# Expert biases in the sparse stages: written into the PSUM banks instead of multiplied in

## The chip, the core and the metric

One core of one Trainium2 chip runs the whole program. The metric is the time of one execution on the device in microseconds. Engines: PE is TensorE (PEld its weight loads), DVE VectorE, ACT ScalarE, POOL GpSimd, SP SyncE; a "q" behind a name means its sequencer. PS is PSUM, eight banks of 128 x 512 fp32.

## The reference

Four decoder layers, each an attention over 256 keys and a feed-forward stage, on 8 x 256 = 2048 tokens of width 256. The change touches the feed-forward stages of layers 1 and 2, mixtures of eight experts of which each token takes two:

```python
def _L1_ffn_ref(x, Wr, W1, b1, W2, b2):          # hidden width 1024
    logits = x_flat @ Wr
    w, ind = jax.lax.top_k(logits, K)            # K = 2
    w = jax.nn.softmax(w, axis=-1)
    combine = jnp.einsum('tke,tk->te', jax.nn.one_hot(ind, E, dtype=x.dtype), w)
    def body(acc, params):
        W1e, b1e, W2e, b2e, ce = params
        h = jax.nn.gelu(x_flat @ W1e + b1e, approximate=False)
        y = h @ W2e + b2e
        return (acc + ce[:, None] * y, None)
```

Layer 2 does the same with a hidden width of 512 on tokens normalised and scaled by norm_weight. What matters here are b1e and b2e: each expert has its own row of biases for the hidden values and for the output.

## The kernel before, in words

The kernel is written by hand: one block per engine, each with its own order of instructions, held together by semaphores (`wait_ge`, `then_inc`). A layer l runs attention, then its feed-forward stage; `sparse(l)` is that stage for l in (1, 2), once in each engine's block.

**Routing and plan.** `route(l)` finds the two experts of every token, `plan(l)` (VectorE) sorts the 4096 token-expert pairs by expert and cuts them into NT = 39 tiles of 128 rows, each tile of one expert. It writes `table` (line 1960 on: row 0 the number of the weight split that the tile needs, row 1 the offset of its weights in a ring of two slots), `upto_e` (tiles up to each expert) and `is_e` (line 1963, for every tile a column that marks its expert's row). GpSimd gathers the tokens of each tile from DRAM by index (line 639).

**One tile i** goes through these steps. The products are fp32 accuracy out of three products of parts: high x high, low x high, high x low.
- a: TensorE transposes the tile (line 995), ScalarE writes the high part xh (line 1374 in layer 1, 1378 in layer 2), VectorE the low part xl (lines 1991, 1993).
- b: TensorE makes the hidden values in bank 1 + h, h < nh, nh = 2 in layer 1 and 1 in layer 2 (width 1024 and 512): first a bias product (line 1005) of `of_e` with `b1s`, which starts the accumulation, then six products (lines 1008 to 1010). ScalarE applies gelu and writes hn (line 1385). `of_e` (line 1999) is VectorE's copy of the tile's column of `is_e` over 128 columns, so that the product picks the expert's bias row; b1s and b2t hold the rows in a high and a low part, made by `split_biases` (line 1969 on).
- d: TensorE transposes hn (line 1019), ScalarE writes the high part hh (line 1390), VectorE the low part hl (line 2005).
- e: TensorE makes the output in bank 5: a product with b2t (line 1028), then 3 x 8 in layer 1 and 3 x 4 in layer 2 (lines 1031 to 1033). VectorE copies it to yo (line 2014), SP stores it.

**Orders written out by hand.** TensorE: d(i-1), b(i), a(i+1), e(i-1). ScalarE: hh of i-1, gelu of i, xh of i+1. VectorE: hl of i-1, of_e of i+1, xl of i+1, yo of i-1. So xl of i+1 has to follow gelu of i on ScalarE, and TensorE's e(i-1) and d(i) lie between b(i) and b(i+1). VectorE's of_e waits (line 1998) for the split that its tile needs, by a value loaded from `table` into a register; TensorE loads the ring offset in the same way (line 981).

**Weights.** `wslot` has two slots, filled by GpSimd's DMA queue (lines 520, 523). `split(e)` on GpSimd (line 620 on) waits until every tile of expert e-2 is done, writes whi (line 629) and wlo (line 631) of expert e; then `reload(e)` issues the load of expert e+2. After the splits of experts 2 and 3 GpSimd issues 16 and 5 late gathers. Experts 0 and 1 are split during the attention before, by ScalarE and VectorE. The biases come through SP (lines 461, 462), 512 KB and 128 KB in layer 1, ahead of the stores of the tokens.

Of the kernel before, what the change touches and what calls it, by code (L numbers as in the profile page):

```python
# [25 lines left out]
F32 = mybir.dt.float32  # L26
# [33 lines left out]
RING = 4096  # L60
W0 = KC * 9 * P + 9 * D
# [20 lines left out]
def _columns():  # L82
    at = 0
    for name, n in [("gate", 8), ("bq1", 2), ("bk1", 2), ("bq3", 2), ("bk3", 2), ("gamma_l", 2), ("gamma_h", 2),
                    ("b1_0", 9), ("norm_w", 2), ("conv_w", 24), ("conv_b", 8),
                    ("low", 1), ("low16", 1), ("expert16", 1), ("part", 1)]:
# [8 lines left out]
def build(nc, io, upto=8):  # L95

    ctx = ExitStack()
    with ctx:
# [40 lines left out]
        table = sb("table", [1, 2, NT], I32)  # L139
        upto_e = sb("upto_e", [1, 8], I32)  # L140
        is_e = sb("is_e", [P, NT], F32R)
# [68 lines left out]
        of_e = sb("of_e", [P, 4, P], F32R, fs)  # L210
# [6 lines left out]
        b1f = sb("b1f", [P, 8 * P], F32, fs)  # L217
        b1s = sb("b1s", [P, 8 * P], F32R, fs)
        b2g = sb("b2g", [P, D], F32, fs)
        b2t = sb("b2t", [P, D], F32R, fs)  # L220
# [23 lines left out]
        bh = hn[:].bitcast(F32R)  # L244
# [14 lines left out]
        def probs_at(t, h):  # L259

            return probs[:, 2 * (t % 2) + h, :] if t % 4 < 2 else probs2[:, 2 * (t % 2) + h, :]

# [44 lines left out]
        bias_v, split_hi, split_done, late_in = sem("bias_v"), sem("split_hi"), sem("split_done"), sem("late_in", 3)  # L307
# [55 lines left out]
        def _(sp):  # L363
# [34 lines left out]
            for l in lo_l:  # L398
# [54 lines left out]
                if l == 0:  # L453
                    sp.wait_ge(xo_done[0], B)
                    sp.dma_start(b2f[:], io["b2_0"]).then_inc(bias_in, 16)
# [52 lines left out]
        def _(pool):  # L508
# [41 lines left out]
            for l in lo_l:  # L550
# [121 lines left out]
        def _(pe):  # L672
# [298 lines left out]
            def sparse(l):  # L971
# [1322 lines left out]
```

## Time and profile before

| what | value |
|---|---|
| median of 3 runs | 1754.4 us (1753.94 to 1757.75) |
| the profiled execution's own time | 1754.48 us |
| its span, first to last instruction | 1752.7 us |
| mean granted TensorE clock | 0.914 |
| busy: PE, DVE, ACT, POOL | 1419.9, 1089.1, 735.7, 596.2 us |
| chain that ended last, by engine | PE 62%, DVE 19%, DMA 7%, issue 5%, ACT 3%, POOL 3% |
| sparse stage of layer 1, of layer 2 | about 616 to 928 us, about 1199 to 1370 us |

The times of rows are microseconds from the span's start. In a timeline a row gives start, duration, engine, line, operation, output and inputs, shapes, how many were merged, and in brackets the idle time ahead of it with what ended it. Products overlap in TensorE's pipeline: a row's duration is not its share of the time, the distance from one start to the next is. A granted clock of 1.00 is 2.4 GHz.

### The profile page before, as it was taken

The numbers are of one execution on the slowest core, as the hardware profiler recorded it, in microseconds if no ns is written. First come the engines' busy times: TensorE is split into PE (matmuls) and PEld (weight loads), VectorE is DVE, ScalarE is ACT, GpSimd is POOL, SyncE is SP. The second block draws the span as 40 slices with busy tenths as digits, with TensorE's granted clock in tenths as the row PEclk, the third lists the DMA queues.
The fourth block names the chain that finished last, engine by engine and source line by source line (L and its number), as shares of the span: only waits on it lengthen the run. The fifth ranks groups of instructions, "written<-read, shape, count | busy, mean of one in ns | idle before, by whom it ended". The sixth has DMA issues, their size and how long they took to land.

```text
span 1752.7 us, 29427 instructions
## 1 busy us (share of the span) xinstructions
PE 1419.9 (81%) x9854; PEld 1012.8 (58%) x9880; DVE 1089.1 (62%) x2375; ACT 735.7 (42%) x1458; POOL 596.2 (34%) x648
## 2 busy tenths in 40 slices
PE   1499949997999499997997599946999866996875
PEld 1255538874565278886895356625888533554433
DVE  6266662245885735554535588585655566868697
ACT  2155543422786133332331178622434223871342
POOL 4463240012540036656305454003762543521000
PEclk9999969998999689998999789976999986998988
DMA  8997220049981322442114999022461496930001
GB/s 272 226 167 90 31 76 1 1 146 217 120 101 49 114 64 65 145 147 72 36 55 149 230 140 118 26 81 67 132 194 66 152 236 116 129 39 1 0 13 36
DMA packets 142237, 180.58 MB, mean 103 GB/s; under 512 B 21576, under 2 KB 110158, under 8 KB 142096
## 3 DMA queue, kind: packets, MB, share of 16 engines
q0 software_dynamic: 77472, 94.96, 31.8%
q1 hardware_dynamic: 64656, 84.16, 14.7%
q8 instruction: 69, 1.13, 0.3%
q14 instruction: 40, 0.33, 0.1%
HBM read 120.32 MB, written 50.07 MB: 97 GB/s over the span
## 4 chain that ended last, share of the span: by engine, by line
PE 62%; DVE 19%; DMA 7%; issue 5%; ACT 3%; POOL 3%; SPq 1%; DVEq 0%; another core or an unknown queue 0%; POOLq 0%; ACTq 0%
PE PS L853 7%; PE PS L793 7%; DVE nm L1714 3%; PE PS L828 3%; PE PS L893 3%; PE PS L1033 3%; PE PS L1031 3%; PE PS L1032 3%; PE PS L1009 3%; PE PS L1008 3%; PE PS L1010 3%; PE PS L1019 2%; DMA stack<-qk_parts 2%; DVE xng L1588 2%; PE PS L1005 2%
## 5 line engine op out<-in xcount | busy, mean ns | idle before, releaser
L1714 DVE TENSOR_REDUCE nm<-PS 128x2 f32<-128x512 f32 x512 | 336.0, 680 | 129.8 <-PE PS L793 53.8
L793 PE MATMUL PS<-stack 48*128 48x256 f32 x1024 | 141.5, 357 | 81.5 <-DVE nm L1714 39.0
L793 PEld LDWEIGHTS PS<-stack 48*128 48x128 f32 x1024 | 85.2, 205 | 167.5 <-DVE nm L1714 86.7
L548 POOL DMA_DIRECT2D stack<-mt x128 | 71.1, 556 | 325.2 <-ACT mt L1299 325.0
L1290 ACT ACTIVATE probs<-PS 128x512 f32<-128x512 f32 x256 | 139.0, 594 | 54.5 <-PE PS L836 30.8
L1290 ACT ACTIVATE xng<-PS 128x512 f32<-128x512 f32 x256 | 139.0, 595 | 46.2 <-PE PS L836 29.3
L1385 ACT ACTIVATE hn<-PS 128x512 f32<-128x512 f32 x117 | 70.2, 600 | 148.9 <-PE PS L1010 148.9
L1031 PE MATMUL PS<-whi,hh 128*128 x468 | 132.2, 282 | 0.0
L1032 PE MATMUL PS<-whi,hl 128*128 x468 | 132.2, 282 | 0.0
L1033 PE MATMUL PS<-wlo,hh 128*128 x468 | 132.1, 282 | 0.0
L1390 ACT ACTIVATE hh<-PS 128x512 fp32r<-128x512 f32 x117 | 65.9, 597 | 152.5 <-PE PS L1019 152.5
L828 PE MATMUL PS<-stack 49*128 49x256 f32 x1024 | 112.2, 297 | 4.3 <-ACT xng L1290 1.4
L629 POOL TENSOR_TENSOR whi<-wslot,zero 128x4096 fp32r<-128x4096 f32 (+1 forms) x12 | 63.7, 5310 | 143.6 <-PE PS L1033 143.6
L1999 DVE CAST of_e<-is_e 128x128 fp32r (+1 forms) x78 | 91.2, 1170 | 26.9 <-POOL wlo L631 16.0
L666 POOL DMA_INDIRECT wslot<-ys_sorted,pos x64 | 61.8, 965 | 122.3 <-DMA ys_sorted<-yo 59.7
L2005 DVE TENSOR_TENSOR hl<-PS,hh 128x512 fp32r<-128x512 f32 x117 | 77.1, 687 | 41.2 <-ACT hh L1390 41.2
L1009 PE MATMUL PS<-whi,xl 128*128 x234 | 94.4, 403 | 0.0
L1008 PE MATMUL PS<-whi,xh 128*128 x234 | 94.2, 403 | 0.0
L1010 PE MATMUL PS<-wlo,xh 128*128 x234 | 94.1, 402 | 0.0
L685 PE MATMUL PS<-ident,xng 128*128 128x128 f32 x192 | 34.9, 345 | 70.2 <-DVE xng L1588 56.8
L828 PEld LDWEIGHTS PS<-stack 49*128 49x128 f32 x1024 | 84.0, 195 | 13.1 <-issue 10.2
L1031 PEld LDWEIGHTS PS<-whi,hh 128*128 128x128 f32 x468 | 89.5, 191 | 0.0
(297 smaller groups left out, 3403.7 us busy)
## 6 DMA issues: line engine op xcount, KB each, us to landing
stack<-qk_parts POOLq DMA_DIRECT2D x128, 256.0 KB, 4.2
qk_parts<-stack SPq DMA_DIRECT2D x32, 512.0 KB, 5.0
qk_parts<-q_parts SPq DMA_DIRECT2D x32, 512.0 KB, 8.3
stack<-qk_parts POOLq DMA_DIRECT2D x128, 128.0 KB, 3.7
wslot<-W_dram POOLq DMA_DIRECT2D x16, 1024.0 KB, 7.3
ys_sorted<-yo SPq DMA_DIRECT2D x78, 128.0 KB
wide<-ctxT_dram SPq DMA_DIRECT2D x16, 512.0 KB, 6.9
wslot<-W_dram POOLq DMA_DIRECT2D x16, 512.0 KB, 5.4
```

Of the source, the lines that this page charges most:

```text
L793: mm = pe.matmul(PS[:, (2 * t + h) % 3, qt * S:(qt + 1) * S], q[rows, qt * P:(qt + 1) * P], kk[rows], start=(l > 0 or qt == 0), stop=(l > ...
L828: mm = pe.matmul(PS[:, 3 + (2 * t + h) % 3, kt * S:(kt + 1) * S], kk[rows, kt * P:(kt + 1) * P], q[rows], start=(l > 0 or kt == 0), stop=( ...
L853: mm = pe.matmul(PS[32 * strip:32 * strip + 32, 6, 0:S], vpad[:, 2 * b + kt, (DH + 1) * head:(DH + 1) * head + 32], probs_at(t, h)[:, kt * ...
L1008: pe.matmul(PS[:, 1 + h, :], xh[:, p, c, :], hi[:, w], start=False, stop=False)
L1009: pe.matmul(PS[:, 1 + h, :], xl[:, p, c, :], hi[:, w], start=False, stop=False)
L1010: mm = pe.matmul(PS[:, 1 + h, :], xh[:, p, c, :], lo[:, w], start=False, stop=(c == KC - 1))
L1031: pe.matmul(o, hh[:, j, :], hi[:, w], start=False, stop=False)
L1032: pe.matmul(o, hl[:, j, :], hi[:, w], start=False, stop=False)
L1033: mm = pe.matmul(o, hh[:, j, :], lo[:, w], start=False, stop=(j == nj - 1))
L1290: nc.scalar.activation(probs_at(t, h), PS[:, 3 + (2 * t + h) % 3, :], ACT.Exp, scale=SCALE).then_inc(exp_done, 1)
L1714: nc.vector.tensor_reduce(nm[:, j % 2, at:at + 2], PS[:, (2 * t + h) % 3, :].rearrange("p (q n) -> p q n", q=2), AX.X, ALU.max, negate=Tru ...
L1999: nc.vector.tensor_copy(of_e[:, q, :], is_e[:, ds(i, 1)].bitcast(F32).broadcast_to([P, P])).then_inc(e_done, 1)
```

## The change

The bias products are gone. `bb` holds, for two experts, one 128-partition copy of the rows of b2 and b1 (256 + 1024 or 256 + 512 values in every partition), loaded per expert by GpSimd's queue from a DRAM array in which each row stands 128 times: the first two after the attention, those of expert e between whi and wlo of `split(e)`, whose wlo now waits for the transfer. ScalarE copies the b1 row into bank 1 + h and VectorE the b2 row into bank 5 (`pre`), and the products add to them (start=False throughout; three products prime the banks' accumulation once per layer). The wait for the split moves from VectorE to ScalarE, and both engines load an offset from a third row of `table`. `is_e`, `of_e`, b1s, b2t and `split_biases` go; b2_0's load of layer 0 counts on another semaphore. The order on ScalarE becomes hh of i-1, gelu of i, pre of i+1, xh of i+1, on VectorE hl of i-1, xl of i+1, yo of i-1, pre of i.

```diff
         def biases(l, e):
+            return bb[:, e % 2 * BIAS:e % 2 * BIAS + D + NJ[l] * P]
@@ SP, layers 1 and 2
                     sp.wait_ge(xo_done[l], B)
-                    sp.dma_start(b1f[:, 0:NJ[l] * P], io[f"b1_{l}"]).then_inc(bias_in, 16)
-                    sp.dma_start(b2g[:], io[f"b2_{l}"]).then_inc(bias_in, 16)
@@ GpSimd
+                    def load_biases(e):
+                        nc.gpsimd.dma_start(biases(l, e), io[f"b_{l}"][e * P:(e + 1) * P, :]).then_inc(bias_in, 16)
                         nc.gpsimd.tensor_tensor(wh, w, zero[:].broadcast_to([P, n]), ALU.add).then_inc(split_hi, 1)
+                        load_biases(e)
                         pool.wait_ge(split_hi, SPLITS * (l - 1) + 2 * CUTS + e - 1)
+                        pool.wait_ge(bias_in, 16 * (EXPERTS * (l - 1) + e + 1))
                         nc.gpsimd.tensor_tensor(wl, w, wh.bitcast(F32), ALU.subtract).then_inc(split_done, 1)
...
+                    pool.wait_ge(xo_done[l], B)
+                    for e in range(2):
+                        load_biases(e)
                     for e in range(2):
                         reload(e)
@@ TensorE
                 def b(i, q, off):
                     pe.wait_ge(xl_done, n0 + i + 1)
-                    pe.wait_ge(e_done, n0 + i + 1)
                     for h in range(nh):
-                        if not (isinstance(i, int) and n0 + i == 0):
-                            pe.wait_ge(gelu_done, h0 + nh * i - nh + h + 1 if not (isinstance(i, int) and i == 0) else h0)
-                        pe.matmul(PS[:, 1 + h, :], of_e[:, q, :], b1s[:, h * 512:(h + 1) * 512], start=True, stop=False)
+                        pe.wait_ge(pre_done, h0 + nh * i + h + 1)
...
                 def e(i, q, off):
                     pe.wait_ge(hl_done, h0 + nh * i + nh)
-                    if not (isinstance(i, int) and n0 + i == 0):
-                        pe.wait_ge(yo_done, n0 + i)
+                    pe.wait_ge(e_done, n0 + i + 1)
                     o = PS[:, 5, 0:D]
-                    pe.matmul(o, of_e[:, q, :], b2t[:], start=True, stop=False)
...
+                for bank in (1, 2, 5):
+                    pe.matmul(PS[:, bank, :], in_row[:, 0, :], in_row[:, 0:4, :].rearrange("p j n -> p (j n)"), start=True, stop=True)
                 pe.wait_ge(hot_done, 2 * l)
@@ ScalarE
+                def pre(i):
+                    off = act.value_load(table[0:1, 2, ds(i, 1)], min_val=0, max_val=BIAS)
+                    act.wait_ge(split_done, act.value_load(table[0:1, 0, ds(i, 1)], min_val=1, max_val=2 * EXPERTS))
+                    for h in range(nh):
+                        if not (isinstance(i, int) and i == 0):
+                            act.wait_ge(gelu_done, h0 + nh * i - nh + h + 1)
+                        nc.scalar.activation(PS[:, 1 + h, :], bb[:, ds(off + (D + h * 512), 512)], ACT.Identity).then_inc(pre_done, 1)
...
                         d(i - 1)
                         b(i)
+                        pre(i + 1)
                         a(i + 1, q)
@@ VectorE: plan, then sparse
-                ts(upto_e[:], upto[0:1], 1.0 + (NT + 1) * (l - 1), None, ALU.add)
-                ts(is_e[:], of, col("expert16"), None, ALU.is_equal).then_inc(tables, 1)
+                ts(table[0:1, 2, :], odd[0:1], float(BIAS), None, ALU.mult)
+                ts(upto_e[:], upto[0:1], 1.0 + (NT + 1) * (l - 1), None, ALU.add).then_inc(tables, 1)
...
-                def b(i, q):
-                    dve.wait_ge(split_done, dve.value_load(table[0:1, 0, ds(i, 1)], min_val=1, max_val=2 * EXPERTS))
-                    nc.vector.tensor_copy(of_e[:, q, :], is_e[:, ds(i, 1)].bitcast(F32).broadcast_to([P, P])).then_inc(e_done, 1)
+                def pre(i):
+                    off = dve.value_load(table[0:1, 2, ds(i, 1)], min_val=0, max_val=BIAS)
+                    if not (isinstance(i, int) and n0 + i == 0):
+                        dve.wait_ge(yo_done, n0 + i)
+                    nc.vector.tensor_copy(PS[:, 5, 0:D], bb[:, ds(off, D)]).then_inc(e_done, 1)
...
                         d(i - 1)
-                        b(i + 1, q)
-                        a(i + 1, q % 2)
-                        e(i - 1, q % 2, 2 * k + q // 2 + 2)
+                        a(i + 1, q)
+                        e(i - 1, q, k + 2)
+                        pre(i)
...
-                    split_biases(l)
                     route(l)
```

## Rows read from the trace of the kernel before

**Rows 1.** Window of layer 2: us, busy of PE, PEld, DVE, ACT, POOL, PEclk, DMA, GB/s.

```profile
1280.00:1330.00 50.00, 45.98 (x303) 40.10 (x301) 29.75 (x58) 19.93 (x47) 29.05 (x12) 1.00 0.44 157
```

**Rows 2.** Timeline of one tile in layer 1: start, us, engine, line, operation, tiles.

```profile
771.03 0.39 PE L1005 MATMUL PS<-b1s,of_e 128*128 128x512 f32 x1
...
771.26 0.40 PE L1008 MATMUL PS<-whi,xh 128*128 x1
...
772.74 0.19 PEld L1028 LDWEIGHTS PS<-b2t,of_e 128*128 128x128 f32 x1
...
772.83 0.60 ACT L1385 ACTIVATE hn<-PS 128x512 f32<-128x512 f32 x1 [1.00 <-PE PS L1010]
772.85 0.19 PEld L1031 LDWEIGHTS PS<-whi,hh 128*128 128x128 f32 x1
...
773.74 0.49 DVE L1991 TENSOR_TENSOR xl<-PS,xh 128x128 fp32r<-128x128 f32 x2 [2.39 <-ACT xh L1374]
...
776.60 0.19 PEld L1005 LDWEIGHTS PS<-b1s,of_e 128*128 128x128 f32 x1
```

**Rows 3.** Timeline of one tile in layer 2.

```profile
1288.48 0.40 PE L1008 MATMUL PS<-whi,xh 128*128 x1
...
1290.07 0.60 ACT L1385 ACTIVATE hn<-PS 128x512 f32<-128x512 f32 x1 [1.12 <-PE PS L1010]
...
1290.56 0.62 ACT L1378 ACTIVATE xh<-PS,cols 128x128 fp32r<-128x128 f32 x2
...
1291.22 0.61 DVE L1993 SCALAR_TENSOR_TENSOR xl<-PS,cols,xh 128x128 fp32r<-128x128 f32 x2 [1.05 <-ACT xh L1378]
```

**Rows 4.** Timeline of layer 1 around one split; then hl by its source line (ns min/median/max).

```profile
752.38 9.02 POOL L631 TENSOR_TENSOR wlo<-wslot,whi 128x4096 fp32r<-128x4096 f32 x1
...
754.91 6.58 DVE L1999 CAST of_e<-is_e 128x128 fp32r x1
...
761.41 0.48 DVE L1991 TENSOR_TENSOR xl<-PS,xh 128x128 fp32r<-128x128 f32 x2
...
762.03 0.49 PE L1005 MATMUL PS<-b1s,of_e 128*128 128x512 f32 x1 [1.35 <-DVE xl L1991]
...
L2005 DVE TENSOR_TENSOR hl<-PS,hh x117: 670/691/694, 625.7 to 1367.1; 128x512 fp32r<-128x512 f32 x117
```

**Rows 5.** TensorE's waits in the window of layer 1's sparse stage: us, times, longest.

```profile
PE PS L1005 <- DVE xl L1991: 16.4, 7, 8.7
```

**Rows 6.** VectorE's timeline around its register loads; then line 1998 in the second window.

```profile
617.81 0.49 DVE L1991 TENSOR_TENSOR xl<-PS,xh 128x128 fp32r<-128x128 f32 x2
618.45 0.23 DVE L1999 CAST of_e<-is_e 128x128 fp32r<-128x128 f32 x1 [0.15 <-issue]
...
1343.64 0.69 DVE L2005 TENSOR_TENSOR hl<-PS,hh 128x512 fp32r<-128x512 f32 x1 [0.54 <-ACT hh L1390]
1344.66 0.23 DVE L1999 CAST of_e<-is_e 128x128 fp32r x1 [0.33 <-issue]
...
L1998 DVEq TENSOR_LOAD <-table x1: 492/492/492, 1343.7 to 1343.7; - x1
```

**Rows 7.** VectorE's timeline of layer 2: first and last of 39 yo copies.

```profile
1212.15 0.42 DVE L2014 COPY yo<-PS 128x256 f32<-128x256 f32 x1 [0.47 <-PE PS L1033]
...
1369.67 0.42 DVE L2014 COPY yo<-PS 128x256 f32<-128x256 f32 x1 [1.90 <-PE PS L1033]
```

**Rows 8.** GpSimd's timeline of layer 1: starts of the first three splits.

```profile
669.12 7.01 POOL L629 TENSOR_TENSOR whi<-wslot,zero 128x4096 fp32r<-128x4096 f32 x1 [36.24 <-PE PS L1033]
...
714.50 7.01 POOL L629 TENSOR_TENSOR whi<-wslot,zero 128x4096 fp32r<-128x4096 f32 x1 [7.65 <-PE PS L1033]
...
745.29 7.01 POOL L629 TENSOR_TENSOR whi<-wslot,zero 128x4096 fp32r<-128x4096 f32 x1 [6.75 <-PE PS L1033]
```

**Rows 9.** DMA issues by form: count, KB each, median us to landing.

```profile
wslot<-W_dram POOLq DMA_DIRECT2D x16, 1024.0 KB, 7.3
...
wslot<-W_dram POOLq DMA_DIRECT2D x16, 512.0 KB, 5.4
```

More of the change, by code:

```diff
@@ L60 @@
 RING = 4096
+BIAS = D + 8 * P
 W0 = KC * 9 * P + 9 * D
@@ L85, in _columns @@
                     ("b1_0", 9), ("norm_w", 2), ("conv_w", 24), ("conv_b", 8),
-                    ("low", 1), ("low16", 1), ("expert16", 1), ("part", 1)]:
+                    ("low", 1), ("part", 1)]:
         COLS[name] = (at, n)
@@ L138, in build @@
         tile_e = sb("tile_e", [P, 3, NT])
-        table = sb("table", [1, 2, NT], I32)
+        table = sb("table", [1, 3, NT], I32)
         upto_e = sb("upto_e", [1, 8], I32)
-        is_e = sb("is_e", [P, NT], F32R)
         iotas = sb("iotas", [P, P])
@@ L209, in build @@
         rs.close()
-        of_e = sb("of_e", [P, 4, P], F32R, fs)
         xg = sb("xg", [P, 2, D], F32, fs)
@@ L1000, in b @@
                     pe.wait_ge(xl_done, n0 + i + 1)
[L1001 removed]
                     for h in range(nh):
[L1003 to L1005 removed]
+                        pe.wait_ge(pre_done, h0 + nh * i + h + 1)
                         for c in range(KC):
                             w = ds(off + (c * nj * P + h * 512), 512)
[L1008 to L1010 removed]
+                            add = lambda x, w: pe.matmul(PS[:, 1 + h, :], x[:, p, c, :], w, start=False, stop=True, skip_group_check=True)
+                            add(xh, hi[:, w])
+                            add(xl, hi[:, w])
+                            mm = add(xh, lo[:, w])
                         mm.then_inc(hid_mm, 1)
@@ L1024, in e @@
                     pe.wait_ge(hl_done, h0 + nh * i + nh)
-                    if not (isinstance(i, int) and n0 + i == 0):
-                        pe.wait_ge(yo_done, n0 + i)
+                    pe.wait_ge(e_done, n0 + i + 1)
                     o = PS[:, 5, 0:D]
-                    pe.matmul(o, of_e[:, q, :], b2t[:], start=True, stop=False)
+                    add = lambda x, w: pe.matmul(o, x, w, start=False, stop=True, skip_group_check=True)
                     for j in range(nj):
                         w = ds(off + (KC * nj * P + j * D), D)
-                        pe.matmul(o, hh[:, j, :], hi[:, w], start=False, stop=False)
-                        pe.matmul(o, hl[:, j, :], hi[:, w], start=False, stop=False)
-                        mm = pe.matmul(o, hh[:, j, :], lo[:, w], start=False, stop=(j == nj - 1))
+                        add(hh[:, j, :], hi[:, w])
+                        add(hl[:, j, :], hi[:, w])
+                        mm = add(hh[:, j, :], lo[:, w])
                     mm.then_inc(tiles_done, 1)
@@ L1392, in sparse @@
                 a(0, 0)
+                act.wait_ge(idx_mm, 2 * l)
+                act.wait_ge(tables, l)
+                act.wait_ge(bias_in, 16 * (EXPERTS * (l - 1) + 2))
+                pre(0)
                 b(0)
+                pre(1)
                 a(1, 1)
@@ L1408, in sparse @@
                         b(i)
+                        pre(i + 1)
                         a(i + 1, q)
@@ L2015, in sparse @@
                 dve.wait_ge(tables, l)
-                b(0, 0)
+                dve.wait_ge(bias_in, 16 * (EXPERTS * (l - 1) + 2))
                 a(0, 0)
-                b(1, 1)
+                pre(0)
                 a(1, 1)
@@ L2023, in turn @@
                     if i + 1 < NT:
-                        b(i + 1, (i + 1) % 4)
                         a(i + 1, (i + 1) % 2)
                     e(i - 1, (i - 1) % 2, (i - 1) // 2 + 1)
+                    if i < NT:
+                        pre(i)
                 turn(1)
                 turn(2)
-                n = (NT - 4) // 4
+                n = (NT - 4) // 2
                 with dve.Fori(0, n) as k:
-                    for q in range(4):
-                        i = 4 * k + q + 3
+                    for q in range(2):
+                        i = 2 * k + q + 3
                         d(i - 1)
-                        b(i + 1, q)
-                        a(i + 1, q % 2)
-                        e(i - 1, q % 2, 2 * k + q // 2 + 2)
-                for i in range(4 * n + 3, NT + 1):
+                        a(i + 1, q)
+                        e(i - 1, q, k + 2)
+                        pre(i)
+                for i in range(2 * n + 3, NT + 1):
                     turn(i)
@@ L2250, in layout @@
         np.where(np.arange(P) == 1, -1.0, 0.0).astype(np.float32).reshape(P, 1),
-        np.where(np.arange(P) // 8 == 1, -1.0, 0.0).astype(np.float32).reshape(P, 1),
-        (np.arange(P) % 8).astype(np.float32).reshape(P, 1),
         np.arange(P, dtype=np.float32).reshape(P, 1),
```

34 lines of the change are left out of this document (9 added, 25 removed).

## The prediction

> **What bounds the kernel now.** I read the profile's page first: TensorE has the largest busy time and the largest share of the chain of waits. The change touches only the two sparse stages (layers 1 and 2, 39 tiles each), so I then read, inside them, the stretches by window, the timeline of one tile in each layer, the waits of TensorE and the instructions of the sequencers. A window of layer 2 shows TensorE busy for 45.98 of 50 us at the full granted clock of 1.00, that is 2.4 GHz [rows 1]. In layer 1 one tile takes 7.30 us (from the real products the reader can lay out two bias products of 0.23, twelve hidden products of 0.23, a transpose pair, a b2 product of 0.12, 24 output products of 0.12 and eight transposes of 0.87 in all) and TensorE never pauses: xl is ready at 774.23, the next tile's first product starts at 776.60 [rows 2]. Layer 1 is bound by TensorE, with 2.4 us to spare on the chain gelu, xh, xl. In layer 2 the same chain is nearly as long as the work: gelu starts 1.59 after the first real product, xh 0.49 after gelu, xl 0.66 after xh and lasts 0.61 [rows 3]; with 0.14 from xl to the next product (761.89 to 762.03 [rows 4]) and the bias product's 0.23 that is 3.72 us for a tile whose work on TensorE is about 3.9 (half of 7.30, plus half of the transpose pair and of the b2 product, which are not halved). Whatever is put into that chain in layer 2 is paid.
>
> **Part 1, products removed.** Per tile of layer 1 two bias products and one b2 product: 2 x 0.23 (771.03 to 771.26) + 0.12 (772.74 to 772.85) = 0.58 us [rows 2]. All lie on the path in layer 1: 39 x 0.58 = -22.6 us, and the period becomes 6.72. In layer 2 it is 0.35 per tile, which the chain below swallows.
>
> **Part 2, of_e removed.** VectorE's cast of_e (normally 0.23 us) takes 6.58 when it starts during GpSimd's wlo, ends with it, and xl comes behind it: TensorE idles 1.35 us [rows 4]. TensorE's waits for xl in layer 1 sum to 16.4 us in 7, the longest 8.7 [rows 5]; the longest is a late split (part 4) and about 0.4 is the start, so these stalls are worth -7.3 us. The new VectorE copy reads SBUF and writes a PSUM bank, which no row shows. The nearest rows by operation are the stalled casts, the nearest by operands is hl, which also has one operand in each memory: 117 of them, those beside GpSimd's splits among them, last at most 694 ns [rows 4]. I take no stall, the operands being the nearer likeness; the other end is a rival. The Trainium skill says the same (VectorE: DVE Perf Modes, "Why PSUM operands drop a tier"; SBUF, "Who interferes with whom"): a PSUM operand excludes the two-port mode, and only that mode or two SBUF inputs contend with GpSimd. By it this unknown is 0 and not the rival's price; the trace agrees as far as hl goes.
>
> **Part 3, the ScalarE writes.** Between gelu of tile i and xh of tile i+1 ScalarE now does two register loads (offset, split number), a wait and one (layer 2) or two (layer 1) 128x512 writes. A write costs the 0.5 by which consecutive activations of this size follow each other [rows 3]; gelu reads and writes one memory each, so the direction is my assumption (0.45 to 0.65). For a register load the nearest rows are VectorE's: hl starts at 1343.64, its successor's TENSOR_LOAD starts at 1343.7, lasts 0.49, and the cast starts at 1344.66, 1.02 after hl; a shorter case is 0.64 (617.81 to 618.45) [rows 6]. The load starts only when the instruction ahead of it has started, so the sequencer does not run ahead past the semaphore wait. Two loads: 1.28 to 2.04; I take 1.5, nearer to the low end, because the second shares the queue's start-up.
> Layer 2: 1.59 + 1.5 + 0.5 + 0.66 + 0.61 + 0.14 = 5.0 us per tile. Before, yo of the first tile starts at 1212.15 and of the last at 1369.67, 157.5 us for 38 periods [rows 7]. After: 190.0, so +32.5. The bounds of the load give 4.78 to 5.54 per tile, -8.4 to +20.5.
> Layer 1: gelu's start to xl's was 0.91 (772.83 to 773.74), of which 0.49 is gelu; with 1.5 and two writes it is 1.5 + 1.0 + 0.42 = 2.92, then xl 0.49 and 0.14: the next product can start 3.55 after gelu. TensorE is free for it 776.60 - 0.12 - 772.83 = 3.65 after gelu [rows 2]. Cost 0, with 0.1 to spare; that cover is gone at the upper bound (+0.4 per tile, some +13 us). Fill: tile 1 has no output products to hide the chain, +1.8 in layer 1 (1.5 + 1.0 less the two bias products' 0.46 and 0.2 of the planner), +2.0 in layer 2.
> VectorE's new copy needs one load behind yo and ends some 1.4 after yo's start; hl then ends before TensorE comes to the output products (0.87 + 2.76 + 0.3 after the last ones). Hidden in both layers; the cover is the hidden products.
>
> **Part 4, the bias loads on GpSimd.** Split of one expert in layer 1 is whi 7.01 + wlo 9.02 + gaps = 16.1 us [rows 4, 8]. Now wlo waits for a 640 KB load issued after whi: 512 KB take 5.4 us to land and 1024 KB take 7.3 on this queue [rows 9], so 5.9, and the split is 22.1. Behind that wait stand wlo, the gathers and the reloads; ScalarE waits for wlo at the tile's pre, with xh behind it. A split starts with the end of expert e-2 and is needed 0.87 + (n-1) x period later, less what follows it, for an expert e-1 of n tiles. Before: with n = 2 16.1 - (0.87 + 7.30 - 0.63) = 8.6, which is the 8.7 seen. After, what follows is pre, pre, xh, xl: 2.05. n = 2: 22.1 - (0.87 + 6.72 - 2.05) = 16.6. Expert 2 has four tiles ((745.29 - 714.50) / 7.3), and GpSimd was free only 7.65 before its split: (714.50 - 7.65 - 669.12) + 6.0 = 43.7 against 6 x 6.72 = 40.3 for the six tiles, 3.4 late [rows 8], then 3.4 + 22.1 - (0.87 + 3 x 6.72 - 2.05) = 6.5. Together 23.1 against 8.7: +14.4 us. After the 8.7 gap TensorE ran at half clock for a while, worth about 2 us there; one gap more, +2.1. With landing at 4.2 or 7.3 the waits are some 5 less or 5 more. In layer 2 half the elements make a split of about 13; at 5.0 us per tile only an expert of three tiles waits, +4 (0 to 4).
> The two first bias loads stand ahead of both reloads and now hold them until the attention's end; split 2 starts 50 us and more after that, so 0. SP loses two issues ahead of the token stores, VectorE the bias splits: both lie beside the router's chain on TensorE and ScalarE, 0. The three priming products lie in the pause before the late index products, 0. In the planner is_e goes and a one-partition row comes: -0.2 per layer.
>
> **Sum.** Layer 1: -22.6 - 7.3 + 14.4 + 2.1 + 1.8 - 0.2 = -11.8. Layer 2: +32.5 + 4 + 2.0 - 0.2 = +38.3. Total +26.5. The profiled execution took 1754.5 us (span 1752.7), the median of the three runs is 1754.4; so **1781 us**, slower.
>
> **Rivals.**
> A, faster: sequencers run ahead. If ScalarE's loads ran while gelu waits for its semaphore, pre would only wait for gelu's end (0.65): layer 2 has 1.59 + 0.65 + 0.5 + 0.66 + 0.61 + 0.14 = 4.15, 157.7 for 38, as now; and if GpSimd issued the bias load beside whi, its 5.9 would lie under whi's 7.0, and the n = 2 wait would be 10.7. Layer 1: -22.6 - 7.3 + 2.0 + 0.3 = -27.6; layer 2: +2.6; 1729.5 us. It decides where two loads cost under 0.65. Against it: TENSOR_LOAD starts with hl and not before [rows 6]. The Trainium skill's Perfetto Trace Analysis, section "DVE / Act Engine Instruction", has it this way: the sequencer pushes an instruction with its wait into a queue and goes on to fetch. By that rule the loads are hidden; the trace here disagrees. Chance 0.08.
> A', only the loads are hidden, not the bias transfer: layer 2 keeps its period, but at 4.15 per tile its splits of 13 us make several experts wait, +9; layer 1 -11.8; about 1753. Chance 0.08.
> B: the VectorE copy is stalled by GpSimd as of_e was. Two stalls per split in layer 1, 6.6 at most for wlo and some 4.7 for whi, less 0.5 of slack each: 10 x 6 = 60, and 10 in layer 2: about 1850. It stands ahead of hl on VectorE, which TensorE needs. Chance 0.06.
> C: TensorE's clock falls in layer 2, since it is idle 1.4 of 5 us: in the chain 1.59 would grow towards 3. Before, at 92% busy, it was 1.00 [rows 1]. Up to +30 within the main case's upper part.
>
> **Numbers.** The forecast has 0.78. Its own range is 1765 to 1813 (loads 1.28 to 2.04 in both layers, landing 4.2 to 7.3). With A' the range is 1752 to 1813, leaving out A, B and tails, about 2 in 10. A measurement of this kernel tells 0.2% (3.5 us) from no change: faster 0.11 (A and part of A'), same 0.04, slower 0.85.
>
> **What would show it.** Layer 2: yo to yo 5.0 us, TensorE idle 1.4 per tile before L1008's first product, released by xl; TENSOR_LOADs on ScalarE's queue directly behind gelu's start. Layer 1: 6.7 us per tile, no stalled VectorE copy, wlo some 6 us after whi, one wait near 16 and one near 6. The forecast is wrong if ScalarE's pre starts 0.65 after gelu, or if layer 2's period stays under 4.3.

## The result, and the profile after

| kernel | median us | ratio to the kernel before, 95% interval | layer 1 us | layer 2 us |
|---|---|---|---|---|
| before | 1755.5 | | 294.6 | 157.5 |
| after | 1782.9 | 1.0157 [1.0141, 1.0173] | 281.5 | 195.5 |

Slower by 27.4 us; forecast were 26.5. The last two columns, used for every kernel below, are the distance from the first to the last of the 39 yo copies of a sparse stage in the profiled execution. A period is the distance from one yo copy to the next, so they hold 38 periods; the usual period is the one that most tiles take. For layer 2 before it is [rows 7]; the others, from VectorE's timelines, first of the kernel before in layer 1:

```profile
632.53 0.42 DVE L2014 COPY yo<-PS 128x256 f32<-128x256 f32 x1 [1.81 <-PE PS L1033]
...
927.12 0.42 DVE L2014 COPY yo<-PS 128x256 f32<-128x256 f32 x1 [3.34 <-PE PS L1033]
```

and of the kernel after, both layers:

```profile
636.23 0.42 DVE L2024 COPY yo<-PS 128x256 f32<-128x256 f32 x1
...
917.72 0.42 DVE L2024 COPY yo<-PS 128x256 f32<-128x256 f32 x1 [3.31 <-PE PS L1030]
...
1207.97 0.41 DVE L2024 COPY yo<-PS 128x256 f32<-128x256 f32 x1
...
1403.52 0.42 DVE L2024 COPY yo<-PS 128x256 f32<-128x256 f32 x1 [3.09 <-PE PS L1030]
```

Layer 1 gained 13.1 us, layer 2 lost 38.0. The profiled execution took 1787.4 us, 4.5 above its median and 32.9 above the profiled execution of the kernel before. Of these 32.9 us, 24.9 lie in the two columns and 8 outside: the first yo is 3.7 later, and from the last yo of layer 1 to the first of layer 2 it takes 5.2 longer (917.72 to 1207.97 against 927.12 to 1212.15). Part of this is the start of the two stages, which the columns don't hold. From the planner's last instruction (616.19 and 1198.99 before, 618.35 and 1192.75 after) to the first yo it takes 17.9 instead of 16.3 us in layer 1 and 15.2 instead of 13.2 in layer 2, 1.5 and 2.1 more. The rest was not traced to the change.

Windows of the kernel after (columns as in [rows 1]): a stretch of layer 1, the stretch of layer 2 of [rows 1], then two behind layer 1's longest wait:

```profile
640.00:720.00 80.00, 80.00 (x549) 73.32 (x548) 29.73 (x72) 44.40 (x84) 40.91 (x23) 1.00 0.30 95
...
1280.00:1330.00 50.00, 37.55 (x220) 31.99 (x221) 18.37 (x47) 20.42 (x45) 25.10 (x15) 0.93 0.55 177
...
798.90:803.30 4.40, 4.38 (x10) 3.47 (x11) 1.79 (x4) 0.80 (x2) 0.00 (x0) 0.50 0.98 354
803.50:807.50 4.00, 4.00 (x34) 3.86 (x34) 0.62 (x3) 2.02 (x4) 0.36 (x1) 1.00 0.44 167
```

In layer 1 TensorE is still busy without a break; in layer 2 it fell from 45.98 to 37.55 of 50 us. The 0.93 of that window is 1.00 up to 1322.1 and 0.50 for most of what follows: this is behind one wait for a split, and the products there are 0.43 apart, those of the tile below 0.23:

```profile
1323.34 0.63 PE L1010 MATMUL PS<-whi,xl 128*128 x1
1323.76 0.63 PE L1010 MATMUL PS<-wlo,xh 128*128 x1
```

One tile of layer 2, by the timelines of ScalarE, VectorE and TensorE; between them the register reads on ScalarE's sequencer (lines 1387 and 1388 in the stretch 1290 to 1296: ns min/median/max, start):

```profile
1290.41 0.49 PE L1010 MATMUL PS<-whi,xh 128*128 x1 [1.40 <-DVE xl L2001]
...
1292.10 0.60 ACT L1397 ACTIVATE hn<-PS 128x512 f32<-128x512 f32 x1 [2.08 <-PE PS L1010]
...
L1387 ACTq TENSOR_LOAD <-table x1: 274/274/274, 1292.2 to 1292.2; - x1
...
L1388 ACTq TENSOR_LOAD <-table x1: 282/282/282, 1292.8 to 1292.8; - x1
...
1293.49 0.60 ACT L1392 ACTIVATE PS<-bb 128x512 f32 x1 [0.79 <-ACT hn L1397]
1294.02 0.61 ACT L1381 ACTIVATE xh<-PS,cols 128x128 fp32r<-128x128 f32 x2
...
1294.67 0.61 DVE L2001 SCALAR_TENSOR_TENSOR xl<-PS,cols,xh 128x128 fp32r<-128x128 f32 x2 [3.01 <-ACT xh L1381]
...
1295.51 0.49 PE L1010 MATMUL PS<-whi,xh 128*128 x1 [0.62 <-DVE xl L2001]
```

Product to gelu 1.69, gelu to write 1.39, write to xh 0.53, xh to xl 0.65, xl to the next product 0.84: 5.10 us. Against [rows 3] the 1.39 + 0.53 stand where 0.49 stood. The first read starts 0.1 behind gelu's start, and so it is in every tile of ScalarE's loop in both layers (0.08 us).

TensorE's waits for xl, in layer 1 (against [rows 5]) and in layer 2:

```profile
PE PS L1010 <- DVE xl L1999: 23.0, 4, 14.8
...
PE PS L1010 <- DVE xl L2001: 47.3, 37, 3.2
```

Of the 23.0 us in layer 1, 2.0 are the start of the stage (1.0 before) and 21.0 are three waits for a split: 3.8, 14.8 and 2.4.

GpSimd's timeline of the first split in layer 1 and of the one that the longest wait waited for:

```profile
669.95 7.01 POOL L629 TENSOR_TENSOR whi<-wslot,zero 128x4096 fp32r<-128x4096 f32 x1 [34.85 <-PE PS L1030]
676.92 0.59 POOL L621 DMA_DIRECT2D bb<-b_dram  x1
681.91 9.04 POOL L633 TENSOR_TENSOR wlo<-wslot,whi 128x4096 fp32r<-128x4096 f32 x1 [4.41 <-DMA bb<-b_dram]
...
776.64 7.00 POOL L629 TENSOR_TENSOR whi<-wslot,zero 128x4096 fp32r<-128x4096 f32 x1 [10.61 <-PE PS L1030]
783.60 0.56 POOL L621 DMA_DIRECT2D bb<-b_dram  x1
787.70 8.80 POOL L633 TENSOR_TENSOR wlo<-wslot,whi 128x4096 fp32r<-128x4096 f32 x1 [3.54 <-DMA bb<-b_dram]
```

wlo starts 5.0 and 4.1 us behind the issue. Last, VectorE's new copy by its source line (ns min/median/max):

```profile
L2009 DVE COPY PS<-bb x78: 427/428/429, 621.2 to 1399.4; 128x256 f32 x78
```

Not one of the 78 is held up, though six splits per layer run beside them.

### The profile page after: what moved, and what is told of

It reads as the page before. It is cut to its first block, busy times and chain, and to the rows that moved or that the text cites. A ratio compares the mean times of both kernels' runs of the same rounds, so it can differ in the third digit from the quotient of the medians.

```text
span 1785.5 us, 30051 instructions
## 1 busy us (share of the span) xinstructions
PE 1401.4 (78%) x9663; PEld 988.4 (55%) x9691; DVE 1021.7 (57%) x2367; ACT 800.6 (45%) x1576; POOL 604.5 (34%) x664
## 4 chain that ended last, share of the span: by engine, by line
PE 54%; DVE 18%; DMA 7%; POOL 6%; issue 6%; ACT 4%; ACTq 2%; SPq 1%; DVEq 1%; another core or an unknown queue 0%; POOLq 0%
PE PS L1010 8%; PE PS L858 7%; PE PS L798 7%; PE PS L1030 5%; DVE nm L1733 3%; PE PS L833 3%; PE PS L898 3%; POOL wlo L633 2%; POOL whi L629 2%; PE PS L808 2%; DVE amx L2167 2%; DVE xng L1607 2%; PE PS L841 1%; DMA stack<-qk_parts 1%; DMA bb<-b_dram 1%
## 5 line engine op out<-in xcount | busy, mean ns | idle before, releaser
L798 PE MATMUL PS<-stack 48*128 48x256 f32 x1024 | 142.4, 359 | 79.6 <-DVE nm L1733 38.6
L1010 PE MATMUL PS<-whi,xh 128*128 x234 | 104.0, 445 | 75.1 <-DVE xl L2001 47.3
L1030 PE MATMUL PS<-whi,hh 128*128 x468 | 139.9, 299 | 3.6 <-DVE hl L2015 3.6
L1999 DVE TENSOR_TENSOR xl<-PS,xh 128x128 fp32r<-128x128 f32 x78 | 19.1, 286 | 182.2 <-ACT xh L1377 182.2
L1392 ACT ACTIVATE PS<-bb 128x512 f32 x117 | 67.2, 596 | 87.6 <-ACT hn L1397 57.4
L1010 PEld LDWEIGHTS PS<-whi,xh 128*128 128x128 f32 x234 | 46.3, 198 | 92.8 <-issue 85.4
L633 POOL TENSOR_TENSOR wlo<-wslot,whi 128x4096 fp32r<-128x4096 f32 (+1 forms) x12 | 81.5, 6789 | 43.2 <-DMA bb<-b_dram 43.2
L2001 DVE SCALAR_TENSOR_TENSOR xl<-PS,cols,xh 128x128 fp32r<-128x128 f32 x78 | 23.8, 346 | 122.0 <-ACT xh L1381 122.0
```

The costliest lines, as they stand in the source:

```text
L798: mm = pe.matmul(PS[:, (2 * t + h) % 3, qt * S:(qt + 1) * S], q[rows, qt * P:(qt + 1) * P], kk[rows], start=(l > 0 or qt == 0), stop=(l > ...
L1010: add = lambda x, w: pe.matmul(PS[:, 1 + h, :], x[:, p, c, :], w, start=False, stop=True, skip_group_check=True)
L1030: add = lambda x, w: pe.matmul(o, x, w, start=False, stop=True, skip_group_check=True)
L1392: nc.scalar.activation(PS[:, 1 + h, :], bb[:, ds(off + (D + h * 512), 512)], ACT.Identity).then_inc(pre_done, 1)
```

## The experiments

The theory: in layer 2 each microsecond that ScalarE's queue spends between gelu and xh is paid, reads and write alike; in layer 1 the time is TensorE's, plus split waits lengthened by the bias transfer. The rivals: the reads are hidden and the write or the clock costs; the gain in layer 1 came from the stalls alone. Unless it is said otherwise, an edit is made to the kernel after. A ratio is to the kernel before, timed beside each run (its median lay between 1755.2 and 1757.6 us).

**1. ScalarE's reads ahead of its wait for gelu.** `look` holds the two value_loads of `pre`.

```diff
                         d(i - 1)
+                        regs = look(i + 1)
                         b(i)
-                        pre(i + 1)
+                        pre(i + 1, regs)
                         a(i + 1, q)
```

> ScalarE reads the two registers of tile i+1 ahead of its wait for gelu(i) instead of behind it; nothing else moves. My theory (the reads stand in the chain gelu, reads, bias write, xh, xl, product): the second sparse stage's period falls from 5.1 us by the 1.39 us from gelu's start to the write less the 0.60 us that gelu itself runs, to about 4.3 us, 38 times 0.8 = 30 us less, about 1753 us in all; the first stage keeps its 6.7 us. Rival 1 (the reads are hidden in the queue anyway, and the write on ScalarE or the fallen clock is the price): no change, 1783. Rival 2 (the chain through VectorE's reads takes over): a period of 4.6 or more, a gain under 20 us.

Measured: 1772.1 us, 1.0104 [1.0076, 1.0131]; layer 1 284.9, layer 2 180.6. ScalarE's timeline in layer 2:

```profile
1287.37 0.60 ACT L1402 ACTIVATE hn<-PS 128x512 f32<-128x512 f32 x1 [1.46 <-PE PS L1010]
1288.15 0.60 ACT L1397 ACTIVATE PS<-bb 128x512 f32 x1 [0.18 <-ACT hn L1402]
```

The reads ran behind hh, under the products (hh starts at 1285.31, the first TENSOR_LOAD at 1285.39), and the write starts 0.78 behind gelu's start instead of 1.39. It is not 0.60, since the write waits for gelu's end by semaphore, 0.18 more. The usual period is 4.5 where 4.3 was expected, and 38 x 0.6 = 23 us would have gone; 15 did, and the whole time fell by 10.8 instead of 30, a miss. The rest came back in two places, periods of 10.0 and 8.2 us around splits. So the reads are a cost (rival 1 falls). The gain is as small as rival 2 has it, but not for its reason: the chain of the result's section with 0.78 for 1.39 is 4.49 us, so nothing of VectorE's is needed to fill the period. Layer 1 is 3.4 longer, its long periods 12.0 and 10.4 instead of 10.9 and 9.4; why was not followed up.

**2. xh ahead of the write.**

```diff
-                        pre(i + 1)
                         a(i + 1, q)
+                        pre(i + 1)
```

> ScalarE makes xh of tile i+1 first and writes the bias behind it; the reads stay with the write. My theory: xh leaves the reads' chain and xl (0.65 us) runs beside the reads; the chain is then gelu 0.60, reads 1.4, write 0.60, product: the second stage's period about 4.5 us, 38 times 0.6 = 23 us less, about 1760 us. Rival (the order on ScalarE is indifferent, since all of it is ScalarE's own time): no change, 1783.

Measured: 1762.3 us, 1.0037 [1.0016, 1.0058]; layer 1 280.2, layer 2 174.8. The gain was expected at 23 and is 20.6, but not as I had put it. ScalarE's timeline:

```profile
1289.46 0.60 ACT L1397 ACTIVATE hn<-PS 128x512 f32<-128x512 f32 x1 [1.45 <-PE PS L1010]
1289.96 0.62 ACT L1381 ACTIVATE xh<-PS,cols 128x128 fp32r<-128x128 f32 x2
1291.07 0.60 ACT L1392 ACTIVATE PS<-bb 128x512 f32 x1 [0.49 <-issue]
...
1293.98 0.62 ACT L1381 ACTIVATE xh<-PS,cols 128x128 fp32r<-128x128 f32 x2
1299.26 0.60 ACT L1392 ACTIVATE PS<-bb 128x512 f32 x1 [4.66 <-POOL wlo L633]
```

xh starts 0.50 behind gelu and the write 1.11 behind xh, not 0.60 and 1.4; the usual period is 4.0, by which 38 x 1.1 = 42 us would have gone. Half of it came back, most in three periods of 8.3, 10.7 and 8.7 us, in which the write waits for wlo. That the total came out near the forecast is luck: a larger gain less a return that was not forecast.

**3. Both edits.**

> Both edits: reads ahead of gelu's wait, and xh ahead of the write. My theory: ScalarE adds to the chain only what runs beside xl, so that the second stage falls to TensorE's own time, 3.7 to 3.9 us a tile, 46 us less or more, 1730 to 1740 us, below the 1755 of the kernel before, for the first stage keeps its gain of 13 us. Rival (something else that came with the change, the write into the product's bank or TensorE's lower granted clock, holds the second stage above the 4.1 us of the kernel before): 1755 or more.

Measured: 1758.7 us, 1.0020 [1.0007, 1.0033]; layer 1 278.4, layer 2 172.4. A miss by some 20 us. The usual period is 3.9 as expected, 148 us for 38; the other 24 us are of two kinds. Sixteen stand in four long periods (7.1, 6.5, 8.4, 9.8). The other eight stand in every fourth period (5.1 to 5.2, one pass of TensorE's loop of four tiles), where TensorE stops twice without a wait that the profile shows:

```profile
PE PS L1022 <- issue: 4.9, 8, 0.9
...
PE PS L1010 <- issue: 3.1, 8, 0.4
```

For the four long ones, GpSimd's groups of the stage and one split:

```profile
L633 POOL TENSOR_TENSOR wlo<-wslot,whi 128x2048 fp32r<-128x2048 f32 x6 | 27.3, 4555 | 21.9 <-DMA bb<-b_dram 21.9
...
1271.18 0.77 POOL L517 DMA_DIRECT2D wslot<-W_dram  x1
1271.92 0.84 POOL L520 DMA_DIRECT2D wslot<-W_dram  x1
1272.73 3.66 POOL L629 TENSOR_TENSOR whi<-wslot,zero 128x2048 fp32r<-128x2048 f32 x1
1276.28 0.61 POOL L621 DMA_DIRECT2D bb<-b_dram  x1
1282.79 4.54 POOL L633 TENSOR_TENSOR wlo<-wslot,whi 128x2048 fp32r<-128x2048 f32 x1 [5.90 <-DMA bb<-b_dram]
```

GpSimd stood 21.9 us before its six low parts. At 5.1 us a tile that was covered but for 3.1 us; at 3.9 it is not: TensorE waits 9.9 us in three tiles for ScalarE's write, which waits for wlo, and 2.6 once for the tokens of a tile. Behind two of these waits its granted clock is 0.50, for 3.4 and 6.8 us.

**4. The write twice in layer 2.**

```diff
+                        if nh == 1:
+                            nc.scalar.activation(PS[:, 6, :], bb[:, ds(off + (D + h * 512), 512)], ACT.Identity)
                         nc.scalar.activation(PS[:, 1 + h, :], bb[:, ds(off + (D + h * 512), 512)], ACT.Identity).then_inc(pre_done, 1)
```

> In the second sparse stage ScalarE writes the bias once more, 128x512 into a bank that nobody reads, ahead of the write that counts. My theory: each microsecond on ScalarE between gelu and xh goes into the period: 38 times 0.60 us = 23 us more, about 1806 us, and the period 5.7 us. Rival (the price is the reads, and the writes overlap with them or with TensorE): under 8 us more. The first stage is untouched and keeps its time.

Measured: 1809.5 us, 1.0317 [1.0294, 1.0340]; layer 1 281.6, layer 2 216.5. A write costs 21.0 / 38 = 0.55 us a tile; the usual period went from 5.09 to 5.62, 0.53. Eleven stretches of the stage have a granted clock of 0.50 here, against one in the kernel after, and the mean over the stage is 0.91 instead of 0.98: several periods of 6.0 to 6.9 us hold them, so a little of the 21.0 is the clock.

**5. The reads alone, put into the kernel before.**

```diff
                         d(i - 1)
                         b(i)
+                        look(i + 1)
                         a(i + 1, q)
```

Here `look` reads rows 1 and 0 of `table`, the ring offset and the split's number (ScalarE waits once per layer for the tables, ahead of its first read).

> The kernel BEFORE the change with two register reads on ScalarE between gelu(i) and xh(i+1), and nothing else of the change; the values are not used. My theory (the reads hold the queue from gelu's start): xh starts 1.39 us behind gelu's start instead of 0.49, the second stage's chain grows from 3.58 to 4.48 us and its period from 3.8 to about 4.5, some 25 us in that stage; the first stage, where ScalarE has slack, keeps its time; about 1779 us. Rival (reads in this place cost nothing without the waits and the write that follow them in the changed kernel): 1755.

Measured: 1771.8 us, 1.0098 [1.0079, 1.0118]; layer 1 294.6 (unchanged), layer 2 175.1. TensorE's waits of that stage:

```profile
PE PS L1005 <- DVE xl L2001: 19.4, 36, 1.4
```

The reads cost 17.6 us where I expected 25. The chain came out right (a usual period of 4.6), but the kernel before has many periods above its usual 3.8 (4.7 to 5.1), and a longer chain hides these. With the write's price the sum is 17.6 + 21.0 = 38.6, beside a loss of 38.0 in layer 2. The agreement is in part luck. The chain of this kernel still holds the bias product (0.3 us a tile, 1296.11 to 1296.44), which the kernel after doesn't have, and the 38.0 hold 3.1 us of a split wait. What the two runs show is that reads and write each cost a large part of the loss.

**6. The bias rows fetched beside the high part.**

```diff
-                        nc.gpsimd.tensor_tensor(wh, w, zero[:].broadcast_to([P, n]), ALU.add).then_inc(split_hi, 1)
+                        nc.gpsimd.tensor_tensor(wh[:, 0:D], w[:, 0:D], zero[:].broadcast_to([P, D]), ALU.add)
                         load_biases(e)
+                        nc.gpsimd.tensor_tensor(wh[:, D:], w[:, D:], zero[:].broadcast_to([P, n - D]), ALU.add).then_inc(split_hi, 1)
```

> The changed kernel with that one edit on GpSimd alone (bias rows fetched after the first 128x256 piece of the high part). My theory: the first stage's periods of 10.9 and 8.1, 21.8 and 8.7, 9.4 and 8.2 us lose 3.5 to 6 us each, about 14 us in all, the second stage's 6.9 and 6.4 go too, some 3 us: 1766 us. Rival (the wait moves to the high part, which starts as late as before, or the transfer beside it makes GpSimd slower): no more than 4 us.

Measured: 1768.7 us, 1.0066 [1.0042, 1.0090]; layer 1 267.7, layer 2 192.2: 13.8 and 3.3 us less. TensorE's waits in layer 1:

```profile
PE PS L1011 <- DVE xl L2000: 13.6, 2, 11.5
```

The longest, behind the expert with two tiles, fell from 14.8 to 11.5, and the waits of the four-tile experts are gone (3.8 and 2.4). The waits fell by 9.4 us and the column by 13.8: most of the other 4.4 is the half clock behind the waits that are gone, in the periods of 8.1 and 8.2 us that followed them.

**7. Edits 3 and 6 together.**

> The kernel with reads ahead of gelu's wait and xh ahead of the write, and in each split the bias rows are fetched after a first 128x256 piece of the high part instead of after all of it, so that they land beside the high part. My theory (in the kernel with both edits the 24 us that the second stage keeps over 38 periods of 3.9 us, and the first stage's 11.1, 24.4 and 8.6 us periods, come from splits that wait 3.5 to 6.5 us for their bias rows): the first stage loses 4.4 + 6 + 2 = 12 us, the second 15 to 20 us; about 1730 us, 25 below the kernel before. Rival (these periods are the weights' reload, or what GpSimd and the DMA queues do anyway): less than 8 us off, 1751 or more.

Measured: 1737.2 us, 0.9896 [0.9868, 0.9924]; layer 1 266.9, layer 2 164.5. This beats the kernel before by 18.7 us. Layer 1 gave 11.5 as expected, layer 2 only 7.9. The passes of TensorE's loop still cost 8 us there, and one split of layer 2 had kept its wait:

```profile
1258.49 0.84 POOL L520 DMA_DIRECT2D wslot<-W_dram  x1
1259.31 0.67 POOL L629 TENSOR_TENSOR whi<-wslot,zero 128x256 fp32r<-128x256 f32 x1
1259.87 0.61 POOL L621 DMA_DIRECT2D bb<-b_dram  x1
1260.45 3.23 POOL L631 TENSOR_TENSOR whi<-wslot,zero 128x1792 fp32r<-128x1792 f32 x1
1270.24 4.54 POOL L634 TENSOR_TENSOR wlo<-wslot,whi 128x2048 fp32r<-128x2048 f32 x1 [6.56 <-DMA bb<-b_dram]
```

This wait is not all of the two long periods beside it (8.4 and 5.9 us). TensorE first waited for the tokens of a tile, up to 1270.17, and then 1.8 us for ScalarE's write behind wlo:

```profile
PE PS L1001 <- DMA xg<-xng: 3.5, 1, 3.5
```

So both the bias rows and the tokens were late while the weights came in.

**8. Weights behind the bias rows.** To number 7:

```diff
                         load_biases(e)
+                        if e == 3:
+                            reload(2)
...
-                        reload(e)
+                        if e != 2:
+                            reload(e)
```

> The fastest version so far (1737.2 us) with the transfers of one expert in another order: the weights of expert 4 are sent for behind the bias rows of expert 3 instead of 1.5 us ahead of them. In that version's second stage this split's low part waited 6.56 us for its bias rows (1263.68 to 1270.24), and two tiles took 8.4 and 5.9 us instead of 3.9; other bias rows of the stage waited 0.1 to 2.3 us. My theory (they queue behind the weights' 1 MB): the wait falls by 4 to 5 us, the second stage from 164.5 to about 160 us, about 1732 us in all; the first stage keeps its time. Rival (the time is the transfer's own or that of the gathers ahead of it): within 2 us of 1737.

Measured: 1737.4 us, 0.9876 [0.9853, 0.9899]; layer 1 267.4, layer 2 163.1. A miss, and its first cause is mine: the wait of 6.56 us belongs to the split of expert 4, behind the weights of expert 5, and the edit turned round the pair before it. GpSimd's timeline, expert 3 and expert 4:

```profile
1246.11 3.27 POOL L633 TENSOR_TENSOR whi<-wslot,zero 128x1792 fp32r<-128x1792 f32 x1
1249.46 4.59 POOL L636 TENSOR_TENSOR wlo<-wslot,whi 128x2048 fp32r<-128x2048 f32 x1
...
1273.42 4.54 POOL L636 TENSOR_TENSOR wlo<-wslot,whi 128x2048 fp32r<-128x2048 f32 x1 [7.22 <-DMA bb<-b_dram]
```

Where the order was turned, the rows landed 3.9 us behind their issue instead of 6.0, and the wait went from 2.31 us (1246.92 in number 7) to none; where it was not, 7.22 are left. That the rows wait behind the weights is borne out for the one split; that the same edit frees expert 4's was not tried. The stage gained only 1.4 us by the edit (163.1 against 164.5), and TensorE waits for tokens twice in it, 1.5 and 1.8 us.

**9. A copy like of_e put back.** Its value is not used.

```diff
                         d(i - 1)
+                        nc.vector.tensor_copy(spare[:, q], iotas[:, 0:1].broadcast_to([P, P]))
                         a(i + 1, q)
```

> The changed kernel with a copy as the one that the change removed put back in its place on VectorE, between hl and xl: one column broadcast to 128x128, float32 to float32r, SBUF to SBUF, into a tile that nobody reads. My theory (in the kernel before this copy was held up by GpSimd's low-part splits, which cost the first stage 7.3 us in periods of 9.1 us): it is held up again, up to 6.6 us for one, and the first stage's periods of about 8.5 to 9 us are back, 5 to 10 us more, 1790 us; the second stage gains at most 2 us. Rival (the copy was cheap and the 9.1-us periods came from something else that the change took away, the wait for the split in VectorE's queue): no change, 1783.

Measured: 1784.9 us, 1.0155 [1.0126, 1.0183]; layer 1 280.9, layer 2 196.6. No change where 5 to 10 us were expected, a miss, and yet the stalls are there: of layer 1's 37 copies eleven take 4.5 to 6.0 us (the expectation of number 10 says ten) instead of 0.22. Where they cost (periods of 7.3 to 8.8), the long periods of 10.9 and 8.1 us of the kernel after are gone.

**10. The same with the early bias rows (on number 6).**

> The kernel with the early bias rows (1768.7 us) and the SBUF-to-SBUF copy of VectorE put back between hl and xl. With the bias waits in place that copy cost nothing in all though ten of the first stage's were held up 4.5 to 6.0 us. Theory now: the stalls' cost was taken out of the split waits, since a tile that is late waits less for its expert; with most of these waits gone it shows, 4 to 10 us more in the first stage, about 1775 us. Rival (a stall of 4.5 us fits between hl and xl without cost, whatever the waits do): within 3 us of 1768.7.

Measured: 1786.2 us, 1.0167 [1.0149, 1.0185]; layer 1 287.5, layer 2 191.8. Layer 1 grew by 19.8 us, twice the upper end of what I expected. VectorE's and GpSimd's timelines around the first split:

```profile
668.96 6.61 POOL L632 TENSOR_TENSOR whi<-wslot,zero 128x3840 fp32r<-128x3840 f32 x1
675.65 8.99 POOL L635 TENSOR_TENSOR wlo<-wslot,whi 128x4096 fp32r<-128x4096 f32 x1
...
670.24 5.43 DVE L2022 CAST spare<-iotas 128x128 fp32r<-128x128 f32 x1
...
678.06 6.67 DVE L2022 CAST spare<-iotas 128x128 fp32r<-128x128 f32 x1
684.64 0.48 DVE L2001 TENSOR_TENSOR xl<-PS,xh 128x128 fp32r<-128x128 f32 x2
```

Each copy ends with GpSimd's instruction, and xl stands behind it; the two periods are 8.1 and 9.1 instead of 6.7, and so it is in four more splits, some 3.7 us each. With the bias wait between whi and wlo GpSimd pauses some 4 us: in number 9's first split one copy was held for 4.66 us, to the end of the high part, and the next, in the pause, took 0.22.

**11. Three products a tile made twice** (their terms count twice).

```diff
+                        pe.matmul(PS[:, 1 + h, :], xl[:, p, 0, :], hi[:, ds(off + h * 512, 512)], start=False, stop=True, skip_group_check=True)
...
+                    add(hl[:, 0, :], hi[:, ds(off + KC * nj * P, D)])
```

> The changed kernel with as many products as before: in each bank of hidden units and in the output bank one product of the tile is made a second time (its term counts twice). My theory (the first stage is TensorE's own time at 1.00 of its clock): 39 x (2 x 0.23 + 0.12) = 22.6 us more there, its period back from 6.7 to 7.3 us; in the second stage the 0.23 us of the extra hidden product lies in the chain, 38 x 0.23 = 9 us more; about 1814 us. Rival (the first stage's shorter period came from the stalls or from the smaller number of waits of TensorE): less than 10 us more in the first stage.

Measured: 1806.8 us, 1.0299 [1.0266, 1.0332]; layer 1 293.5, layer 2 201.2: 12.0 and 5.7 more, where 22.6 and 9 were expected. The usual period of layer 1 is back at 7.3, but the long ones shrank (10.9 to 8.4, 9.4 to 8.2), TensorE's waits for xl there from 23.0 to 17.5 us.

**12. The same with the early bias rows (on number 6).**

> The kernel with the early bias rows (1768.7 us) and the three repeated products per tile. With the bias waits in place they cost the first stage 12 us instead of the 22.6 that their length gives, while its undisturbed period rose by the full 0.6 us. Theory now: the rest was taken out of the split waits; with most of them gone the first stage grows by 18 to 22 us, the second by 6 to 9: about 1795 us. Rival (the repeated products are partly hidden for another reason): again about 12 us in the first stage, 1787 us or less.

Measured: 1804.7 us, 1.0267 [1.0250, 1.0284]; layer 1 288.9, layer 2 199.5. Against number 6 layer 1 has 21.2 us more, of 22.6 by the products' length. The waits had taken the rest in number 11. The whole time is 36.0 above number 6's, 10 more than expected, and the columns hold 28.5 of it (21.2 and 7.3); the first yo is 5.0 later too, and what lies behind the last 5.0 longer, in parts that the edit hardly touches. So the columns are the measure here, not the whole time.

## Why the prediction was right, point by point

**Bounds now.** Right in both layers: layer 1 TensorE, layer 2 the chain with little to spare. Two reads put into the chain of the kernel before cost 17.6 us (number 5), a second write in the kernel after 21.0 (number 4).

**Part 1.** The period of layer 1 is 6.7 (forecast 6.72), and the three products are worth 21.2 of the 22.6 us where few waits stand beside them. Beside the waits they were worth 12.0.

**Part 2.** The copy into PSUM is never held up (427 to 429 ns), so rival B falls, while a copy from SBUF to SBUF is held for up to 6.67 us in number 10. This is what the Trainium skill says of a PSUM operand (VectorE: DVE Perf Modes, "Why PSUM operands drop a tier"; SBUF — State Buffer, "Who interferes with whom"); these two rows agree with it. The size, -7.3, fits the kernel before, where five splits stall of_e. Five periods are 9.1 instead of 7.3, each followed by one 0.3 shorter, 7.5 us; a sixth of 9.1, behind the wait of 8.7, is the half clock and no stall. The five waits themselves are 1.33 to 1.35 us, 6.7 together: in [rows 5] the start is 1.0 and not the 0.4 that I took off. It is no price of the copy as such: the same copy costs 0 in number 9 and 19.8 us in number 10.

**Part 3.** Write 0.5 forecast, 0.53 seen, 0.55 by number 4. Two reads 1.5 forecast, 1.39 seen. A read starts only when the instruction ahead has started, as I had it from VectorE's row [rows 6]; that decides against rivals A and A'. Number 1 confirms it from the other side: behind an earlier instruction the reads are out of the chain. The Trainium skill's Perfetto Trace Analysis ("DVE / Act Engine Instruction") lets the sequencer go on once the waiting instruction is queued; the rows of ScalarE's reads, 0.1 behind gelu's start and never ahead of it, disagree. The chain was forecast at 5.0 and is 5.10: the first product to gelu is 1.69 instead of 1.59 and xl to the product 0.84 instead of 0.75. In layer 1 the 0.1 of cover held. The starts were forecast at +1.8 and +2.0 and are +1.5 and +2.1, from the planner's end to the first yo. The columns leave them out, so layer 2's +38.0 must be set against 32.5 + 4 = 36.5 of the forecast; with its start the stage is +40.1 against +38.3. Layer 1 is -13.1 in its column, -11.6 with its start, against -11.8. The upper bound of the loads in layer 1 has a slip: 0.54 above 1.5 less the 0.1 of cover is 0.44 a tile, some 17 us and not 13; it did not come to bear.

**Part 4.** Mechanism right, sizes off, against each other. In layer 1 the bias rows landed 4.0 to 4.9 us behind their issue, not 5.9, and wlo started 4.1 to 5.1 behind it; the long gap was 14.8, not 16.6, expert 2's 3.8, not 6.5; a third, of the last split, was not in the sum (2.4). Together the split waits are 21.0 against 23.1 forecast, 12.3 more than the 8.7 of before where I had 14.4; that they came so close is luck, one wait left out and two taken too long. The half clock was forecast behind one gap more, +2.1. Behind the long gap both kernels have it (the row with the granted clock 0.50: ten products 0.43 apart, 799.51, 799.94, instead of 0.23, 2.0 us), so that one adds nothing. New is the half clock behind the two short waits, in the periods of 8.1 and 8.2 us: 1.4 and 1.5 above the usual one, 2.9. Layer 2's splits were forecast at +4: two periods of 6.9 and 6.4, 3.1 more.

**Rival C.** It fell for the usual tile: although TensorE is idle in each, the granted clock is 1.00 from 1210 to 1320, and the products of the tile shown follow each other by 0.23 (1290.98, 1291.21). It holds in one place of layer 2. Behind the split's wait of 3.2 us, from 1322.1 to 1328.9, the granted clock is 0.50, the half level of 1.2 GHz, and the tile there takes 6.4 instead of 5.1 us: 1.3 of the 38.0. How near this kernel stands to more of it number 4 shows, with eleven such stretches where each tile waits 0.5 us longer.

**What the steps did not say.** The sum treats products, stalls and split waits as if each had its own price. The sum held; I had worked out each wait at the new period, which I take for the reason, and the errors of part 4 and of the chain, some 1 to 3 us each, went both ways. That the total is within 0.9 us is luck, for the terms are not so near. Taken one by one they don't add up: numbers 9 and 11 against 10 and 12.

## What to carry to other kernels

A register read on an engine's queue does not run ahead of the wait in front of it: put it where the engine has just started something long and has time left, not between two steps of the chain; and write first what another engine waits for. Where a stage waits for something that takes a fixed time from a fixed event, work removed from the stage comes back in part as wait, and here also as half clock behind the wait, so shorten both: here neither ScalarE's order (1758.7) nor the transfer (1768.7) alone, only both edits (1737.2), made the change a gain. A stall's price depends on what pauses beside it; measure it in the kernel that is to keep it.

## What the runs showed of the hardware that I had not expected

- A register read on ScalarE takes 0.27 to 0.28 us, 0.6 with its address and range instructions; VectorE's in [rows 6] took 0.49.
- Behind waits of 2.4 to 14.8 us for a split, the granted clock was 0.50 for up to 6.8 us in which TensorE worked again, at 0.43 a product instead of 0.23; the idle time inside every tile of layer 2 (1.40 us in the one shown) had no such effect.
- Bias rows land 4.0 to 4.9 us behind their issue in layer 1 of the kernel after and 3.3 to 4.4 in layer 2, but in number 7 one wlo started only 10.4 us behind it (1259.87 to 1270.24), where 1 MB of weights had been sent for just ahead.
- A copy held up by GpSimd ends within 0.1 us of GpSimd's instruction, whenever it began (675.67 and 675.57, 684.73 and 684.64 in number 10), so the cost depends on where the copy falls beside GpSimd's instructions: 0 in number 9, 19.8 us in number 10.
